# The tail of a small vision tower: the last attention chunk, the final norms and the MLP in another order

**Trace summary.** One profiled execution on the slowest core, in us unless ns is written; L12 is line 12 of the kernel. 1 busy time (PEld: TensorE's weight loads), 2 busy tenths in 40 slices (PEclk: granted clock), 3 DMA queues, 4 the chain that ended last, 5 costly groups with the idle time before them and its releaser, 6 DMA issues.

```text
span 326.6 us, 12125 instructions
## 1 busy us (share of the span) xinstructions
PE 280.8 (86%) x5288; PEld 206.9 (63%) x5288; DVE 207.9 (64%) x488; ACT 225.8 (69%) x431; POOL 71.4 (22%) x131
## 2 busy tenths in 40 slices
PE   3899999999958898888988888889888887887894
PEld 3899988899846665554655556566455564665451
DVE  3645896767766674766747757476476666774434
ACT  1454879998936468676695675955867769775686
POOL 5002000000011232333314333143233323322000
PEclk9979999999997999999999999989999999999998
DMA  7999999883000000000000000000000000000001
GB/s 291 433 429 425 425 404 342 313 306 150 2 0 2 4 4 0 6 2 2 3 4 2 2 2 4 2 3 2 3 2 4 2 2 2 4 3 2 3 2 68
DMA packets 3971, 29.90 MB, mean 92 GB/s; under 512 B 720, under 2 KB 1232, under 8 KB 1744
## 3 DMA queue, kind: packets, MB, share of 16 engines
q1 hardware_dynamic: 3920, 29.14, 22.4%
HBM read 28.57 MB, written 0.56 MB: 89 GB/s over the span
## 4 chain that ended last, share of the span: by engine, by line
PE 31%; ACT 27%; DVE 24%; POOL 7%; issue 5%; DMA 4%; SPq 1%; POOLq 0%; ACTq 0%
ACT sqp L333 6%; PE ps L634 5%; DMA arena<-in_x 4%; DVE pt L1304 3%; ACT arena L437 3%; ACT L469 3%; POOL pn L1534 3%; PE ps L771 3%; DVE hp L1287 3%; PE ps L861 2%; DVE arena L1324 2%; PE ps L788 2%; ACT arena L432 2%; POOL hs L1512 2%; DVE sm L1297 2%
## 5 line engine op out<-in xcount | busy, mean ns | idle before, releaser
L333 ACT ACTIVATE sqp<-arena 128x3072 f32<-128x3072 f32 x16 | 44.2, 2759 | 14.7 <-DMA arena<-in_x 14.7
L634 PE MATMUL ps<-arena,wp 128*64 128x128 f32 x768 | 48.6, 286 | 2.3 <-DMA arena<-in_x 2.3
L634 PEld LDWEIGHTS ps<-arena,wp 128*64 128x64 f32 x768 | 44.4, 143 | 3.7 <-DVE wp L1180 1.4
L803 PE MATMUL ps<-arena,vo_all 128*128 128x136 f32 x256 | 39.1, 297 | 4.2 <-ACT arena L426 3.9
L803 PEld LDWEIGHTS ps<-arena,vo_all 128*128 128x128 f32 x256 | 33.3, 197 | 11.2 <-ACT arena L426 11.2
L1189 DVE TENSOR_TENSOR sqp<-sqp 128x1536 f32<-128x1536 f32 x16 | 28.1, 1756 | 16.9 <-ACT sqp L333 16.8
L432 ACT ACTIVATE arena<-arena 128x272 f32<-128x272 f32 x32 | 13.7, 429 | 31.7 <-DVE arena L1324 31.6
L1534 POOL TENSOR_TENSOR pn<-arena,ri 128x272 f32<-128x272 f32 x32 | 21.3, 665 | 48.1 <-DVE ri L1299 48.1
L1304 DVE STREAM_TRANSPOSE pt<-pn 128x512 f32<-128x512 f32 x32 | 22.6, 707 | 13.5 <-POOL pn L1534 13.5
L771 PE MATMUL ps<-hp,mu_all 64*64 64x136 f32 x256 | 27.3, 300 | 2.8 <-POOL hs L1512 2.8
L774 PE MATMUL ps<-hs,mu_all 64*64 64x136 f32 x256 | 27.3, 301 | 0.0
(11 more groups left out here) (185 smaller groups left out, 598.6 us busy)
## 6 DMA issues: line engine op xcount, KB each, us to landing
arena<-in_x SPq DMA_DIRECT2D x16, 1536.0 KB, 8.9
pt<-in_pk SPq DMA_DIRECT2D x1, 1280.0 KB, 15.4
pk<-in_pk SPq DMA_DIRECT2D x1, 642.0 KB, 9.3
pk<-in_pk SPq DMA_DIRECT2D x1, 606.0 KB, 7.9
out<-arena SPq DMA_DIRECT2D x4, 136.0 KB, 1.7
hp<-in_pk SPq DMA_DIRECT2D x1, 408.0 KB, 3.3
hp<-in_pk SPq DMA_DIRECT2D x1, 384.0 KB, 8.3
wimg<-x SPq DMA_DIRECT2D x2, 4.2 KB, 1.9
```

What stands on the lines that cost most here:

```text
L333: act.activation(sqp[:, q % 2, :], xin[:, q % RING, :, :].rearrange("p k n -> p (k n)"), ACT.Square).then_inc(s["squares"], 1)
L634: mm = pe.matmul(ps_patch(c)[64 * f:64 * f + 64, :], wp[:, HALF * h2 + j, :], xin[:, q % RING, j, f * PC:(f + 1) * PC], start=(h2 == 0 and ...
L803: mm = pe.matmul(ps_o, vo_all[:, l, hd * 128:hd * 128 + 128], G[:, c, :, :, :].rearrange("p (i h) a t -> p i h (a t)", h=HEADS)[:, :, hd, ...
```

**Timings so far.**

| what | value |
|---|---|
| median of 3 runs (lowest to highest) | 326.88 us (325.22 to 339.21) |
| the profiled execution: time, span | 328.32 us, 326.6 us |
| granted TensorE clock, mean over the span | 0.98 |
| busy share: PE, ACT, DVE, POOL | 86%, 69%, 64%, 22% |
| chain that ended last: PE, ACT, DVE, POOL | 31%, 27%, 24%, 7% |

**Reference program.**

```python
q = lrelu(h @ Wq + bq); k = lrelu(h @ Wk + bk); v = lrelu(h @ Wv + bv)
probs = softmax(where(key_mask == 0, NEG, q @ k.T / sqrt(128)))
att = layernorm(probs @ v + h, eps=1e-8) * gamma + beta
h1 = layernorm(h + att, eps=1e-5)
weights = h1 @ wr + br                       # one routing weight per token
sel = top_k(weights, 8)[:7]                  # 7 of the 17 tokens of an image
y = (gelu(h1[sel] @ w1 + b1) @ w2 + b2) * weights[sel]
out = layernorm(h1 + (h1 with y set at sel), eps=1e-5)
```

**Modification.** Three lists get another order. In the last stage ScalarE makes the queries, keys and values of chunk 7 ahead of the rstd of the sum of group 0; TensorE runs the scores and value tokens of chunk 7 ahead of the probabilities by values of chunk 5; VectorE multiplies by that rstd after the masked scores of chunk 7. After it, the remaining norms, the routing weights and the first MLP units are interleaved in another way, and two PSUM places and the waits that guard them change: the third hidden unit waits for `h1` instead of for all routing weights.

```diff
@@ -246,7 +246,7 @@
             return ps[:, (4, 4, 4, 2)[g], NORM]
 
         def ps_ov(g):
-            return ps[:, (5, 5, 1, 0)[g], NORM]
+            return ps[:, (5, 5, 5, 0)[g], NORM]
 
         def ps_rc(g):
             return ps[:, (6, 6, 6, 3)[g], NORM]
@@ -255,7 +255,7 @@
             return ps[:, (7, 7, 7, 2)[g], NORM]
 
         def ps_rw(g):
-            return ps[:, (5, 7, 6, 3)[g], NORM]
+            return ps[:, (5, 7, 6, 7)[g], NORM]
 
         def norm_pair(t_, lag):
             g, odd = divmod(t_ - lag, 2)
@@ -566,17 +566,17 @@
                     attended_rstd(norm_pair(st, 6))
                 if norm_pair(st, 7) is not None:
                     sum_square(norm_pair(st, 7))
+                if st - 1 < NCH:
+                    projected(st - 1)
                 if norm_pair(st, 8) is not None:
                     sum_rstd(norm_pair(st, 8))
-                if st - 1 < NCH:
-                    projected(st - 1)
             values_out(NCH - 1)
             final_exponential(NCH - 1)
             sum_square(1)
             attended_square(2)
             sum_rstd(1)
+            attended_rstd(2)
             attended_square(3)
-            attended_rstd(2)
             attended_rstd(3)
             sum_square(2)
             sum_square(3)
@@ -1048,9 +1048,11 @@
                 pe.wait_ge(s["h1"], g + 1)
                 if g == 0:
                     pe.wait_ge(s["wrb"], 1)
-                    pe.wait_ge(s["oln"], 2)
+                    pe.wait_ge(s["oln"], 3)
                 if g == 1:
                     pe.wait_ge(s["rln"], 3)
+                if g == 3:
+                    pe.wait_ge(s["ws"], 2)
                 pe.matmul(ps_rw(g), wrb[:, :], wide(h1, g), start=True, stop=True).then_inc(s["wps"], 1)
 
             def norms(st):
@@ -1069,7 +1071,7 @@
                     pe.wait_ge(s["ws"], 1)
                 if u == 2:
                     pe.wait_ge(s["rln"], NW)
-                    pe.wait_ge(s["ws"], NW)
+                    pe.wait_ge(s["h1"], NW)
                 if u >= 3:
                     pe.wait_ge(s["fg"], u - 2)
                 for f in range(2):
@@ -1080,7 +1082,9 @@
             def final_out(p):
                 if p == 0:
                     pe.wait_ge(s["fw2_c"], 3)
-                    pe.wait_ge(s["h1"], NW)
+                    pe.wait_ge(s["ws"], 3)
+                if p == 1:
+                    pe.wait_ge(s["ws"], NW)
                 if p >= 2:
                     pe.wait_ge(s["ysb"], p - 1)
                 pe.wait_ge(s["fg"], 2 * (p + 1))
@@ -1118,34 +1122,35 @@
                 final_scores(st - 2)
                 value_tokens(st - 2)
                 norms(st)
-                if st - 1 < NCH:
-                    project(st - 1)
-                    values(st - 1)
-                probabilities_by_values(st - 3)
+                project(st - 1)
+                values(st - 1)
+                if st - 1 < NCH - 1:
+                    probabilities_by_values(st - 3)
 
             final_scores(NCH - 1)
             value_tokens(NCH - 1)
+            probabilities_by_values(NCH - 3)
             pe.wait_ge(s["pvs"], NCH - 2)
             centre_sum(1)
             centre_attended(2)
             probabilities_by_values(NCH - 2)
+            variance_sum(1)
+            variance_attended(2)
             probabilities_by_values(NCH - 1)
-            variance_sum(1)
             centre_attended(3)
-            variance_attended(2)
+            routing_weight(0)
             variance_attended(3)
-            routing_weight(0)
             centre_sum(2)
+            final_hidden(0)
+            variance_sum(2)
             centre_sum(3)
-            variance_sum(2)
+            final_hidden(1)
             variance_sum(3)
             routing_weight(1)
-            final_hidden(0)
             routing_weight(2)
-            final_hidden(1)
+            final_hidden(2)
             routing_weight(3)
 
-            final_hidden(2)
             for u in range(3, UNITS_MLP):
                 final_hidden(u)
                 if u % 2:
@@ -1452,22 +1457,21 @@
                 final_sum(st - 2)
                 if norm_pair(st, 6) is not None:
                     scaled(norm_pair(st, 6))
-                if norm_pair(st, 8) is not None:
-                    renormalised(norm_pair(st, 8))
                 final_transposed(st - 2)
+            masked(NCH - 1)
+            renormalised(0)
+            final_sum(NCH - 1)
             attended(NCH - 3)
-            masked(NCH - 1)
-            final_sum(NCH - 1)
             final_transposed(NCH - 1)
             attended(NCH - 2)
             attended(NCH - 1)
             renormalised(1)
             scaled(2)
+            weight_out(0)
             scaled(3)
-            weight_out(0)
             renormalised(2)
+            weight_out(1)
             renormalised(3)
-            weight_out(1)
             weight_out(2)
             weight_out(3)
```

**Forecast.** The prediction took the last 35 us as bound by a chain of dependent steps over the engines. +1.1 us at the last centring, about +0.4 at the weight, the same at the end: 326.6 us, range 324.8 to 328.4.

**Outcome.** Slower: a run takes 0.91% more time than it did.

The changed kernel took 329.72 us (median of 19 runs) against 327.12 us for the kernel before: ratio 1.0091, 95% interval 1.0067 to 1.0114, about 3 us slower. The time lies above the predicted range (324.8 to 328.4 us), and the forecast of no change beyond 0.3% missed.

The account below looks back on a forecast made before the run.

Parts of the forecast that it names:

- no change beyond 0.3%: Whole kernel: +1.1 us at the last centring, about +0.4 at the last routing weight, the same end; chance of same 0.96.
- the masking of chunk 7 would start 1.3 us earlier: Start of the last stage: masking of chunk 7 begins at about 294.0 instead of 295.41 us, 1.3 us earlier.
- this is given back: After that masking: values product of chunk 5, its residual sum, centring and variances start some 1.2 us later.
- strongest way to slower: Tail: none of the delay recovered and the matmuls' clock suffers from new gaps, about 329 us; chance of slower 0.02.
- the delay was to shrink: After the last centring: +1.1 us there, 0.7 at the last rstd, about 0.4 at the last routing weight.
- the MLP's lead: Tail: third hidden unit about 1.5 us earlier, MLP ends some 0.6 us earlier, but selection did not wait for it.
- the product of chunk 7 behind two variances: Ahead of the last centring: this order helps move that centring from 299.10 to about 300.2 us.

**Why the prediction of no change was wrong.**

The main cause: the new order at the start of the last stage (the head) leaves TensorE idle for longer around the scores of the last chunk, its granted clock then falls from 2.4 to 1.2 GHz just as the dependent norm matmuls begin, and the loss runs through the routing weights to the end. With the idle time filled by eleven matmuls that compute nothing needed (the fillers), the kernel went from a ratio of 1.0091 down to 1.0038, and the clock over the 4 us that hold those norm matmuls from 0.59 up to 1.00; with the head put back and the new tail kept it stood at 0.9996; with the head alone it stood at 1.008. Averages over many executions agree. Over those that the ratios count, the granted clock, a mean over the span, averaged 0.977 in the changed kernel, 0.977 with the head alone and 0.979 with the values product of chunk 7 put back ahead of two variances; it averaged 0.987 in the kernel before, 0.986 with the idle time filled and 0.989 with the head put back.

The 2.26 us by which the selection came late in the profile, counted from the projection of the last chunk's values, divide into three terms, each the difference of two traces, so that they add up by construction. The clock cost 1.52 us (26.89 us in the changed kernel, 25.37 with the fillers). The order of the head cost 0.97 us at full clock (25.37 with the fillers, 24.40 with the head put back). The new tail gave 0.23 us (24.63 before, 24.40 with the head put back). 1.52 + 0.97 - 0.23 = 2.26. The timed ratios give the same signs, 0.53, 0.42 and -0.04%, but every ratio has an interval of 0.2 to 0.4% either way; so the sizes of the last two terms rest on the traces, one execution each.

Point by point:

- That the masking of chunk 7 would start 1.3 us earlier held: 1.32 us.
- That this is given back held, at a larger size. The multiplication by the rstd of group 0 now follows the masking on VectorE, and the values product of chunk 5 waits for it; it started 1.55 us later, where the prediction had 1.2 (though its own 295.4 us for that multiplication, against a start of the product at 294.05 before, already makes 1.35). For the last centring the prediction had 1.1 us of delay; at full clock, with the fillers, it was 1.20 (8.16 against 6.96 us).
- The step that failed first: the sum took every matmul at the length that it had before. In the changed kernel the last centring was 2.71 us late, not 1.1, because the granted clock was 0.59 over the 4 us that hold the centrings and variances ahead of it: three pairs of 272 columns took 0.95, 1.11 and 1.27 us there, against 0.72 us for such a pair once the clock was back. The prediction named a slower clock after new gaps, with none of the delay recovered, as its strongest way to slower (about 329 us), gave slower a chance of 2% and put the clock at nothing in its sum. Yet the gaps could be counted from that sum, as the time between scores and values product that the reordering opened, and a clock that falls in mid-kernel stood in the trace of the kernel before (0.76 of full speed from 216 to 220 us).
- The second step that failed: the delay was to shrink from 1.1 us at the last centring to 0.7 at the last rstd and 0.4 at the last routing weight, and to be the same at the end. At full clock, with the fillers, it was still 1.09 us at that rstd (14.75 against 13.66 us after the projection of the last chunk's values), 0.92 at that weight (17.22 against 16.30) and 0.74 at the selection. After the last centring, the rest is a chain that waits for itself (rstd of the sum, multiplication, weight, transfer, ranking, transfer), and the new order took little out of it. It also puts the third hidden unit right ahead of the last routing weight on TensorE: both need the last `h1`, the unit started at 306.38 us in the changed kernel and the matmul of the weight only at 307.04. No run has the weight first, so what that would give is not shown.
- That the MLP's lead would be worth nothing held, but the lead itself did not come: the third hidden unit was to run 1.5 us earlier and started 0.36 us later. It was 1.15 us earlier with the fillers (15.80 against 16.95 us), so the low clock took that lead. With the new tail alone the third hidden unit started 2.15 us earlier and the selection 0.23 us, since TensorE then sat 0.76 us until the selection rows landed.
- That the product of chunk 7 behind two variances delays the last centring was only a small part at full clock: with the new tail alone, where it stands so too, the centring was 0.20 us late. With that product put back ahead of the variances in the changed kernel, the time was no better (ratio 1.0094), but the clock was low there for longer, so its price in the full change stays open.

The Trainium skill, "TensorE: Matmul & The Clock Gate", Part 1, says that "the default state is throttled, and activity releases the throttle". The traces agree at the head: the three kernels with TensorE busy 1.95 to 2.01 us of the first 4 us from the projection of the last chunk's values fell to 0.54 to 0.65 in the next 4, the two with 2.60 us and that with 3.90 us stayed at 1.00.

**What to carry to other kernels.**

When a reordering trades work in the middle of TensorE's list for an earlier release elsewhere, add up TensorE's new idle time and ask what comes right behind it; here these were dependent matmuls on the critical path, and running them at the lower clock cost 1.52 us. A trace whose clock drops can be tested cheaply: fill the gap with matmuls into an unused part of PSUM, and see whether the later steps come back. Before counting a delay as recovered, follow the longest fork to the join; here, with the new tail alone, a 2.15 us lead of the MLP bought 0.23 us, since the weights' fork of transfers and ranking set the join.

**What the runs showed of the hardware.**

The clock fell without any single long wait: the longest idle time of TensorE around the head was 1.21 us, with two more of 0.75 and 0.46 us. In the kernel before a single wait of 1.40 us, with more work around it, left the clock at 1.00. Less work in the stretch ahead is not all that decides, though. In the kernel before the clock also fell between 216 and 220 us, after a stretch in which TensorE was busier than at its own head; no run shows why. The columns are bounds, length, TensorE's busy time and matmul records, granted clock, DMA share and GB/s:

```profile
212.00:216.00 4.00, 3.22 (x80) 1.00 0.01 2
216.00:220.00 4.00, 3.44 (x57) 0.76 0.02 4
220.00:224.00 4.00, 3.90 (x89) 0.82 0.00 0
```

The low spell differed between the kernels with the new head (4 us of 0.59 in the changed kernel; 8 us of 0.65 and 0.50 with the values product of chunk 7 put back ahead of two variances; 8 us of 0.54 and 0.61 with the head alone), so one profile does not give its mean price. Among the changed kernel's own executions time and mean granted clock went together loosely: the quickest, 327.27 us, had 0.993, and one of 331.19 us had 0.96, but at 0.97 the times lay between 329.66 and 331.79 us. That mean also holds other falls, as one between 94 and 108 us in every trace. And unneeded work was a gain: eleven extra matmuls made the changed kernel faster, though not faster than the kernel before.
